# A separate input array for every transfer, and three first loads issued by ScalarE

**Trace summary.** How to read it: one execution, slowest core, us unless ns; L and a number is a source line. 1 busy time by engine, 2 the same in 40 slices (tenths; PEclk the granted TensorE clock), 3 DMA queues, 4 the chain that set the end, 5 groups by cost and what they waited for, 6 DMA issues and landing times.

```text
span 169.0 us, 2323 instructions; the slowest of 8 cores (168.4 to 169.1 us)
## 1 busy us (share of the span) xinstructions
PE 159.7 (94%) x736; PEld 105.1 (62%) x736; DVE 103.3 (61%) x285; ACT 76.7 (45%) x146; POOL 61.8 (37%) x88
## 2 busy tenths in 40 slices
PE   6998999999899999999999999999999999999962
PEld 6854568977545654454657845785487548664950
DVE  2730377899984878738865761556256525832694
ACT  3452366988271342113125552573266317531860
POOL 1630224553180033903732554056116602560330
PEclk9999999999999999999999999999999999999996
DMA  6999997880000250000000000000000000000003
GB/s 142 234 295 231 341 303 276 223 277 1 4 0 0 48 200 2 2 0 0 4 0 0 0 0 4 0 0 0 0 0 0 4 0 0 4 0 0 0 4 124
DMA packets 5056, 11.50 MB, mean 68 GB/s; under 512 B 562, under 2 KB 1074, under 8 KB 5044
## 3 DMA queue, kind: packets, MB, share of 16 engines
q1 hardware_dynamic: 5040, 11.35, 22.7%
q10 hardware_dynamic: 4, 0.00, 0.0%
HBM read 10.83 MB, written 0.52 MB: 67 GB/s over the span
## 4 chain that ended last, share of the span: by engine, by line
PE 71%; DMA 7%; SPq 7%; DVE 4%; ACT 4%; POOL 3%; issue 2%; POOLq 0%; DVEq 0%; ACTq 0%
PE bank L586 21%; PE bank L461 16%; PE bank L416 7%; DMA adj_raw<-in_adjT 7%; PE bank L412 6%; PE bank L413 6%; SPq L377 5%; PE bank L420 5%; POOL h_lo L1158 2%; DVE h L1045 1%; PE bank L509 1%; PE bank L566 1%; PE bank L506 1%; PE bank L505 1%; ACT gru_work L814 1%
## 5 line engine op out<-in xcount | busy, mean ns | idle before, releaser
L1141 POOL TENSOR_TENSOR gru_work<-gru_work,h 128x512 f32<-128x512 f32 (+1 forms) x11 | 13.1, 1197 | 33.9 <-ACT gru_work L801 33.9
L1107 POOL TENSOR_TENSOR rstd<-vareps,neghalf 128x2 f32<-128x2 f32 x20 | 14.1, 715 | 29.3 <-DVE vareps L902 20.1
L461 PE MATMUL bank<-adj_raw,cb 128*128 128x512 f32 x48 | 21.8, 598 | 0.9 <-DMA adj_raw<-in_adjT 0.9
L586 PE MATMUL bank<-edges,gn_hi 128*128 128x512 fp8e4 x80 | 20.6, 380 | 0.2
L586 PE MATMUL bank<-edges,gn_lo 128*128 128x512 fp8e4 x80 | 20.5, 379 | 0.0
L1011 DVE SCALAR_TENSOR_TENSOR s_lo<-bank,s_hi 128x512 fp32r<-128x512 f32 x10 | 6.9, 691 | 17.8 <-ACT s_hi L780 17.8
L461 PEld LDWEIGHTS bank<-adj_raw,cb 128*128 128x128 f32 x48 | 8.6, 190 | 11.2 <-issue 10.6
L461 PE MATMUL bank<-adj_raw,h 128*128 128x512 f32 x32 | 14.6, 592 | 0.0
L412 PE MATMUL bank<-h_hi,w_hi 128*128 128x512 f32 (+1 forms) x35 | 14.5, 414 | 0.0
L780 ACT ACTIVATE s_hi<-bank 128x512 fp32r<-128x512 f32 x10 | 6.0, 598 | 17.9 <-PE bank L586 17.9
L586 PEld LDWEIGHTS bank<-edges,gn_lo 128*128 128x128 f16 x80 | 7.8, 98 | 9.4
(11 more groups left out here) (123 smaller groups left out, 336.3 us busy)
## 6 DMA issues: line engine op xcount, KB each, us to landing
adj_raw<-in_adjT SPq DMA_DIRECT2D x16, 256.0 KB, 8.5
rows<-in_adj SPq DMA_DIRECT2D x8, 512.0 KB, 9.2
gru_work<-in_weights SPq DMA_DIRECT2D x1, 704.0 KB, 7.4
gru_work<-in_weights SPq DMA_DIRECT2D x2, 256.0 KB, 10.6
x_and_cols<-in_x SPq DMA_DIRECT2D x1, 266.0 KB, 3.2
x_and_cols<-in_x SPq DMA_DIRECT2D x1, 256.0 KB, 3.5
rms_b<-in_lines SPq DMA_DIRECT2D x1, 256.0 KB, 11.1
out<-x_and_cols SPq DMA_DIRECT2D x1, 256.0 KB, 2.0
```

Source lines behind the costliest of these rows:

```text
L461: last = pe.matmul(GATHER[c][:, :], (cb, inner, cb)[layer][:, m, :], adj_raw[:, c, m, :], start=(m == 0), stop=(m == KT - 1))
L586: last = pe.matmul(P_S[c][:, :], piece[:, m, :], edges[:, m, half(c)], start=(a == 0 and m == 0 and piece is gn_hi), stop=(a == 1 and m == ...
L1107: pool.tensor_tensor(rstd[j][:, ts], vareps[j][:, ts], neghalf[:, ts], ALU.pow).then_inc(rstd_done[j], 1)
L1141: pool.tensor_tensor(z_t[:, c, within(q)], z_t[:, c, within(q)], h[:, ending(c, q)], ALU.mult).then_inc(old_part_done, 1)
```

**Timings so far.**

| what | value |
|---|---|
| time, median of 3 runs | 170.9 us (170.72 to 171.3) |
| profiled execution, span of the slowest core | 169.0 us (cores 168.4 to 169.1) |
| TensorE matmul busy | 159.7 us (94%) |
| VectorE, ScalarE, GpSimd busy | 103.3, 76.7, 61.8 us |
| input read from HBM | 10.83 MB |
| share of the DMA engines busy, slices of 4.2 us from 4.2 to 25 us | 0.9 or more in each |
| SyncE's issues of 16 adjacency tiles, 256 KB each | 8.5 us from issue to landing (median) |
| issues of x, 266 and 256 KB | 3.2 and 3.5 us to landing |

**Task.**

```python
h = relu(layernorm(x))                        # layer 0
agg = eps * h + adj @ h
t = silu(rmsnorm(agg @ W1 + b1) * rms_weight) # 1024 x 512
x = x + (t @ W2 + b2)
h = relu(layernorm(x))                        # layer 1
h = layernorm(h) * gamma + beta
x = x + h + relu((adj @ h) @ W_rel + b_rel + h @ W_root)
h = relu(layernorm(x))                        # layer 2
x = x + (adj @ (h @ W_l2) + b_l2)
h = relu(layernorm(x))                        # layer 3: 5 steps of a gated unit
A = (adj != 0)
for l in range(5):
    agg = A.T @ (h @ weight[l])
    r, z = sigmoid(...), sigmoid(...)
    n = tanh(i_n + r * h_n)
    h = (1 - z) * n + z * h
x = x + h * mask
```

**Patch.** Each input transfer gets a DRAM array that holds exactly its bytes in order. Before, a tile of the transposed adjacency was 128 pieces of 2 KB at a distance of 4 KB, and the weights, the spread rows and x were column ranges of wide arrays. In SBUF nothing moves. The second half of x and the tiles `cols 0 1` and `cols 0 3` are issued by ScalarE, ahead of everything else it does; SyncE's list loses these three.

```diff
 SP_ORDER = [
-    "x 0, x 1, cols 0 0, cols 0 1, cols 0 2, cols 0 3, cols 0 4, cols 0 5, cols 0 6, cols 0 7",
+    "x 0, cols 0 0, cols 0 2, cols 0 4, cols 0 5, cols 0 6, cols 0 7",
...
 ACT_ORDER = [
-    "b1, table 0, bias, norm 0 0, norm 0 1, norm 0 2, norm 0 3, weights 0, gather 0 0, square 0",
+    "x 1, cols 0 1, cols 0 3, b1, table 0, bias, norm 0 0, norm 0 1, norm 0 2, norm 0 3, weights 0, gather 0 0, square 0",
...
             def load_x(c):
-                own = slice(C + CH, C + N) if c else slice(0, C + CH)
-                sp.dma_start(x_and_cols[:, own], x[:, own]).then_inc(x_in[c], 16)
+                sp.dma_start(x_and_cols[:, 0:C + CH], t_in["x0"]).then_inc(x_in[c], 16)
 
             def load_cols(c, m):
-                sp.dma_start(adj_raw[:, c, m, :], adjT[m * P:(m + 1) * P, half(c)]
-                             ).then_inc(adj_in[c * KT + m], 16)
+                sp.dma_start(adj_raw[:, c, m, :], adjT[c, m]).then_inc(adj_in[c * KT + m], 16)
...
-                dst, start, done = ((rms_b, 0, rms_in), (affine_b, H, affine_in))[k]
-                sp.dma_start(dst[:, :], t_in["lines"][:, start:start + (H, 3 * D)[k]]
-                             ).then_inc(done, 16)
+                dst, done = ((rms_b, rms_in), (affine_b, affine_in))[k]
+                sp.dma_start(dst[:, :], t_in[("rms", "affine")[k]]).then_inc(done, 16)
...
-                sp.dma_start(raw[:, start:end], t_in["weights"][:, start:end]).then_inc(WEIGHTS_IN[k], 16)
+                sp.dma_start(raw[:, start:end], t_in[f"weights{k}"]).then_inc(WEIGHTS_IN[k], 16)
...
         @block.scalar
         def _(act):
+            def load_x(c):
+                act.dma_start(x_and_cols[:, C + CH:C + N], t_in["x1"]).then_inc(x_in[c], 16)
+
+            def load_cols(c, m):
+                act.dma_start(adj_raw[:, c, m, :], adjT[c, m]).then_inc(adj_in[c * KT + m], 16)
...
+    def cut(a):
+        return c(a.reshape(tiles, P, -1, 4 * P).transpose(2, 0, 1, 3))
```

More of the change, by code:

```diff
@@ L111, in graph_layers @@
 def graph_layers(nc, t_in, out):
-    x, adj, adjT = t_in["x"], t_in["adj"], t_in["adjT"]
+    adj, adjT = t_in["adj"], t_in["adjT"]
     N, D = adj.shape[0], P
@@ L839, in _ @@
             run(ACT_ORDER, {
-                "b1": load_b1, "table": table,                 "norm": norm_apply, "relu3": input_relu, "gather": agg_hi, "square": square,
+                "x": load_x, "cols": load_cols, "b1": load_b1, "table": table,                 "norm": norm_apply, "relu3": input_relu, "gather": agg_hi, "square": square,
                 "silu": silu, "hidT": hidT_hi, "mlp2": mlp_bias, "yT": y_hi_piece, "relu": conv_relu,
@@ L1177, in blocks, with spread @@
         return a.reshape(-1, P, a.shape[-1]).transpose(1, 0, 2).reshape(P, -1)
-    weights = [inputs["L0_gnn_W1"], blocks(inputs["L0_gnn_W2"]), inputs["L1_gnn_W_rel"],
-               inputs["L1_gnn_W_root"], inputs["L2_gnn_weight"],
-               np.transpose(inputs["L3_gnn_w_hh"]), np.transpose(inputs["L3_gnn_w_ih"]),
-               blocks(np.transpose(inputs["L3_gnn_weight"], (0, 2, 1)).reshape(-1, P))]
-    lines = [inputs[name] for name in ("L0_gnn_rms_weight", "L1_gnn_ln_gamma", "L1_gnn_ln_beta",
-                                       "L2_gnn_bias")]
+    def spread(names):
+        line = np.concatenate([inputs[name] for name in names])
+        return c(np.broadcast_to(line, (P, len(line))))
+    weights = [[inputs["L0_gnn_W1"]], [blocks(inputs["L0_gnn_W2"])],
+               [inputs["L1_gnn_W_rel"], inputs["L1_gnn_W_root"], inputs["L2_gnn_weight"]],
+               [np.transpose(inputs["L3_gnn_w_hh"]), np.transpose(inputs["L3_gnn_w_ih"]),
+                blocks(np.transpose(inputs["L3_gnn_weight"], (0, 2, 1)).reshape(-1, P))]]
     columns = [inputs["L0_gnn_b2"].reshape(P, 1), inputs["L1_gnn_b_rel"].reshape(P, 1),
@@ L1190 @@
     shared = {
-        "weights": c(np.concatenate(weights, axis=1)),
+        **{f"weights{k}": c(np.concatenate(group, axis=1)) for k, group in enumerate(weights)},
         "b1": c(inputs["L0_gnn_b1"]).reshape(1, -1),
-        "lines": c(np.broadcast_to(np.concatenate(lines), (P, sum(map(len, lines))))),
-    }
-    per_core = [dict(shared, adj=c(adj[g]), adjT=c(np.transpose(adj[g])),
-                     x=c(np.concatenate(columns + [np.transpose(inputs["nodemask"][g].reshape(tiles, P))]
-                                        + others + [blocks(x[g])], axis=1)))
-                for g in range(CORES)]
+        "rms": spread(["L0_gnn_rms_weight"]),
+        "affine": spread(["L1_gnn_ln_gamma", "L1_gnn_ln_beta", "L2_gnn_bias"]),
+    }
+    def cut(a):
+        return c(a.reshape(tiles, P, -1, 4 * P).transpose(2, 0, 1, 3))
+    per_core = []
+    for g in range(CORES):
+        mask = np.transpose(inputs["nodemask"][g].reshape(tiles, P))
+        nodes = blocks(x[g])
+        first = nodes.shape[1] // 2
+        per_core.append(dict(shared, adj=c(adj[g]), adjT=cut(np.transpose(adj[g])),
+                             x0=c(np.concatenate(columns + [mask] + others + [nodes[:, :first]], axis=1)),
+                             x1=c(nodes[:, first:])))
     nc = bacc.Bacc("TRN2", target_bir_lowering=False, num_devices=1, dynamic_dma_scratch_size=1024)
```

**Forecast.** Until about 25 us arriving data bounds the kernel, through two DMA waits in a row. At most 0.6 us from rate, less a little for the first x block, gives 170.9 - 0.5 = 170.4 us, range 168.9 to 171.7.

**After the run.** New time over old: 1.031, so slower.

The changed kernel takes 176.5 us (median of 4 runs, 175.65 to 177.54), where the kernel before takes 171.1 us. The ratio is 1.031, with a 95% interval of 1.027 to 1.035: 5.4 us slower. Some executions of any of these kernels show one die at a lower granted clock and take some per cent longer; every ratio here is of executions without that, beside such executions of the kernel before (171.1 or 171.2 us).

What follows compares the result with a forecast made beforehand.

Steps and rivals of the forecast that it cites:

- The likeliest case: Start of the kernel: earlier tiles from a better DMA rate, 0.5 us off, 170.4 us; chance of faster 0.45.
- the strongest way to the other side: ScalarE's queue: the bias row behind 0.78 MB lands near 8.3 us instead of 5.3, giving 171.8 us.
- The slower case: Late bias row delays TensorE's 9.4 us of work to 10.2 through 19.6 us: 171.8 us; chance of slower 0.27.
- loses a little by sharing: First x block at the start: sharing DMA with early tiles takes a little, unsized, off the 0.6 us gain.
- no more than 3% of rate: DMA of the inputs: arrays without gaps raise the 240 GB/s by at most 3%, worth 0.6 us.
- first gate: TensorE waits for an adjacency tile landing at 17.45 us; removing most of the gap before it could win up to 2 us.
- its second: VectorE waits for cols 1 7, landing at 24.05 us; this leaves TensorE only some tenths of a microsecond of gain.
- its bound of 0.6: Most that the gapless arrays' better DMA rate was expected to win, in us.
- The rest of the kernel: Everything after the start stage was to run at its old pace, with no change in time.

**Why the prediction was wrong: the bias row came last in a queue, and TensorE's clock fell while it waited.**

The kernel became 5.4 us slower (176.5 against 171.1 us), and the forecast was 0.5 us faster, with 171.7 as the upper end.

**The main cause.** ScalarE issues the 2 KB bias row behind 0.79 MB of x and adjacency tiles in its own DMA queue. On the slowest core it took 7.7 us to land, and its rounding began at 10.55 us instead of 5.35. TensorE's first products need it; they began at 12.05 us instead of 7.24. With the steps reordered so that nothing at the start waited for the row, and every transfer as in the changed kernel, the kernel took 172.4 us: 4.0 of the 5.4 us were back. With the row merely issued first in its queue it took 173.4: 3.1 us were back. From the first bias product to the first MLP product TensorE has 9.4 us of work at its full clock, and the slowest core's sum up to that MLP product is: 4.8 us of later start, less 2.0 us that TensorE had lost there before (11.4 us elapsed for the 9.4; the profile puts 1.0 down to waits for adjacency tiles) and that the later start swallowed, plus 2.8 us of slower work (12.2 us elapsed after for the same 9.4). That is 5.6 us, and the product began 5.57 us later.

**The likeliest case, faster by 0.5 us.** This is the step that failed. The prediction held that ScalarE's issues would remove most of TensorE's wait before an adjacency tile landed at 17.45 us, less a little for the first x block, and that the arrival of the stage's last tile, `cols 1 7`, would then decide. The three issues alone, with the old arrays, cost 5.8 us (177.0 us). That the row now stood behind 0.79 MB was read from the diff, yet it was told only as the strongest way to the other side. An order of issue within one queue is no chance event; the diff had decided it.

**The slower case, 171.8 us.** The prediction also priced the row's wait, by itself, with no other loss. That mechanism was the right one and its size was not; the price even lay just outside the stated range. It had the row land near 8.3 us, from 240 GB/s shared by both queues; it landed at 8.7 to 10.5 us over the cores of the changed kernel. The estimate counted as many bytes of SyncE's queue as of ScalarE's and did not ask for the last of eight cores. It also let the 9.4 us of work run at its old pace. On the slowest core, after 4.4 us without work, the granted clock was 0.50, which is 1.2 GHz of 2.4, and the three bias products and twelve gather pieces took 1.62 and 4.54 us where 0.7 and 2.60 were due. With 38 warm-up products instead of 14 the clock held on every core, the stretch took 9.0 us on each instead of 10.7 to 11.8, and the kernel took 174.6 us with the row as late as ever. The Trainium skill, TensorE: Matmul & The Clock Gate, Part 1, says that a hardware block sets this clock by how busy the array has been recently; the trace agrees, 1.00 before the gap and 0.50 behind it.

**The x block "loses a little by sharing".** On half of the cores it lost more. From issue to landing the first block took 3.2 to 5.4 us over the cores, against 2.8 to 3.7 before, 5.3 on the slowest core; ScalarE's two adjacency tiles took 8.0 there. With the row put first in ScalarE's queue the kernel was still at 173.4 us, as TensorE waited for `cols 0 1`, the tile it needs second, until 10.6 to 11.8 us; before, it waited for none so early. With nothing waiting for the row, 2.5 us were left over the kernel that has the arrays alone, and in that run the cores with a late x block were the slow ones. The two shares, 4.0 and 2.5 us, are not exact, as no run reordered the row's steps in the kernel with the old issues. SyncE's single queue had brought the first tiles before they were needed; with two queues, tiles needed late move beside tiles needed first, which is how the late arrivals are read here. The Trainium skill, DMA: Bandwidth & Descriptors, section Issuing engines are not separate DMA queues, says that transfers of different issuing engines run on the same 16 DMA engines and interleave, so that a second issuer saves only the time of issuing. The runs agree: with the old arrays the rate from 8 to 18 us was 269 GB/s in the mean of the cores with one issuer and 270 with two.

**The arrays, "no more than 3% of rate".** They gave 16% in the mean of the cores, 311 instead of 269 GB/s between 8 and 18 us (19% on the slowest, 314 instead of 264), with the 2 KB rows per partition unchanged. Alone they took the kernel to 169.9 us. TensorE's waits for adjacency tiles, the prediction's first gate, were then gone on every core, and VectorE's wait for `cols 1 7`, its second, was gone too, which supports its reading of the kernel before; the 1.2 us are twice its bound of 0.6. In the changed kernel this gain hardly shows (176.5 us, and 177.0 with the old arrays), because the start no longer hangs on the tiles.

**The rest of the kernel.** It ran at its old pace, as forecast: 150.7 us from the first MLP product to the end, 151.0 before.

Not shown: why the row's landing differs so much between cores of one run (8.7 to 10.5 us here, 7.6 to 11.7 with the issues alone), and which property of the old layout held the rate down.

**What to carry to other kernels.**

When transfers move to another engine's queue, list what already stood in that queue and who waits for it; a 2 KB row behind 0.79 MB cost more than all tiles won. A second issuing engine added no rate here to DMA engines that were already full (270 against 269 GB/s), it only gave up the order of arrival. What worked best, at 169.9 us, was all large first-needed data in one queue, in the order of need, and the small row at the head of the other. And price a late start on TensorE with the lower clock behind it, not with the delay alone.

**What the runs showed of the hardware.**

- With tiles of 128 rows of 2 KB that lay 4 KB apart in DRAM, a core read 261 to 289 GB/s between 8 and 18 us, and 307 to 314 GB/s when the rows lay one behind the other, with the other inputs repacked too and all 8 cores reading.
- A row of 2 KB, issued at 1.4 us as the first transfer of ScalarE's queue, was in use at 5.1 to 6.3 us over the cores of the kernel before, and at 5.1 to 6.9 with the arrays alone; issued at 2.1 us behind three transfers of 256 KB, at 8.7 to 10.5 us.
- A gap of 4.4 us on TensorE, in which the granted clock fell from 1.00 to 0.50 and which ended at 12.05 us, was followed by a granted clock of 0.50 until 17 us, 0.75 in the next microsecond and 1.00 from 18 us. With the bias row issued first, a wait of 2.7 us that ended at 11.7 us was followed by the same 0.50 from 13 us on.
